# R goes through DRAM without its zeros and GpSimd spreads it by the block mask

## The chip, the cores and the metric

The kernel runs on one core of one Trainium2 chip. A core has TensorE (PE, matrix products, results in PSUM), VectorE (DVE), ScalarE (ACT), GpSimd (POOL) and SyncE (SP, whose queue issues most DMAs). The engines run side by side, each in its own order, and wait for one another by semaphores. The metric is the device time of one execution in microseconds (us); lower is better. Before the change the runs took 436.97 us (median of 3, 435.8 to 437.74).

## The reference

The input x has 16 batches of 256 tokens and 128 channels. One pre-norm layer is computed:

```
x = x + attention(layernorm(x))
    # 16 heads of 8 channels, 256 tokens
    q, k, v = projections; scores = (q.k + q.dist_emb[clip(r - l, -64, 8) + 64]) / sqrt(8)
    out = softmax(scores) v, then the output projection
x = x + ffn(layernorm(x))
    # 8 experts of 64 hidden units; each token goes to the expert with the largest logit
    xs = x * sigmoid(top logit) * mask_e; out += (xs w_up_e * silu(xs w_gate_e)) w_down_e
```

The term with dist_emb is the relative term: the score of query l and key r gets the product of q (of l) with a row of a table that depends on r - l alone.

## The kernel before

One batch is the unit of work, and a loop of 13 steps (written out, batches 2 to 14 as "i0") runs over them. In a step each engine works on several batches at once: the scores and exponentials of batch i0, the maxima of i1, the projections of i2, the layer norm of i3, the output projection and second norm of m1 = i0 - 1, the experts of m2, the result of m3. The function step_all of each engine writes out its order by hand. Batches 0 and 1, with the steps before the loop, and the last batch, behind it, have orders of their own.

**Scores.** They are made twice for each batch, once for the maxima (max_chunk, tile MX; VectorE reduces them, L1751) and once for the exponentials (score_chunk, tile SC; ScalarE takes them, L1126). Each time there are 16 chunks of 128 keys by 512 (16 heads by 32 queries). chunk multiplies keys K4 with queries Z (L561) and then adds the relative term: for every group of four queries the table TZ, shifted by four queries' place, times a moving tile R (L567). R has shape [128 partitions, 16 heads, 64 groups q, 4 places a]. Its partitions are four blocks of 32 rows, one for each place a inside the group; block a holds the query's channels at place a and zeros at the other three. So R is three quarters zeros.

**How R comes about for batches 2 to 15.** GpSimd cuts the projected queries and keys into two halves of 16 bits (QK16, function qk). ScalarE's spread_queries (L1169), twice a batch, copies the queries into QA with stride 4; QA was zeroed at the start (L1369) and its rows are one group longer than a row of queries, so that read without the last group each copy brings its zeros along. SyncE writes QA to the DRAM tensor turned_q (write_queries, two DMAs of 512 KB) and reads four blocks of it into R (load_r, four DMAs of 256 KB). There are three R buffers, two turned_q. PE waits for the four loads (semaphore s_r) ahead of a batch's first chunk for the maxima.

**SyncE's order in a step** is: two rows of the scaled maxima M into Z (load_m, L427), the store of a result, loads of x (XF, XB), then for batch i2 write_keys, write_flat, write_queries, load_keys, load_z (L443), load_r (L408).

**GpSimd's order** (its step_all): a wait for the products XM of VectorE for batch m2 (semaphore s_xm), rstd1(i3) (the first norm's factors, L2112 to L2117), attention(m1), hidden(m2), qk(i2), rstd2(m1), rows2(m1), rows1(i3), residual(i0), result(m3).

**ScalarE's order**: the last two exponentials of m1, experts, turned_x1, load_m, values, hidden_masks(m2), gates_scale(m2) (L1283, it waits for PE's gate and up products), gate_tanh, qk(i2), and then the exponentials of i0 with the other work between: norm1(i3) behind exponential 1, the two spread_queries(i2) behind 5 and norm2(m1), result(m3) (a copy of Y) behind 8.

**VectorE at a step's head**: statistics ln1_stats(i3), max_cut and max_scale(i0) (the maxima for M), ln1_aggregate(i3), masks(m2) (MK, L1900, eight comparisons of 256 elements), rows_mask(m2) (XM, L1912, four products of 1024 elements), then the turns of attention. PE's gate_up(m2, 0) waits for the first two XM, gate_up(m2, 1) for all four; on PE they come right behind pv(m1), the products of exponentials and values (L705).

## Time and profile before

| | before |
|---|---|
| runs, median of 3 | 436.97 us (435.8 to 437.74) |
| profiled execution, its own time | 438.22 us |
| its span | 436.4 us |
| TensorE busy | 399.6 us (92%) |
| VectorE busy | 360.1 us (83%) |
| ScalarE busy | 296.1 us (68%) |
| GpSimd busy | 182.7 us (42%) |
| bytes moved by DMA | 57.77 MB |
| chain that ended last, TensorE's share | 69% |

The profile is of one execution; its span is the time between the first and the last instruction, and the execution's own time is a little longer. Busy time is no measure of what an engine costs: matmuls overlap, and an engine off the critical path may be busy at no cost. "Idle before" names the time in which an engine did nothing just ahead of an instruction, and the releaser the instruction that seems to have ended it; "issue" stands where the profile shows no releaser. Lines (L561) are lines of the kernel, tiles are named without their buffer numbers.

### The profile page before, as it was taken

To read this page: it belongs to the slowest core of one execution; us is meant where nothing else is said; L and a number is where in the kernel's file an instruction comes from. 1 tells how busy PE (TensorE), PEld (TensorE's weight loads), DVE (VectorE), ACT (ScalarE), POOL (GpSimd) and SP (SyncE) were. 2 spreads that over 40 slices of the span, in tenths; PEclk is the share of its full clock that TensorE was granted. 3 is DMA by queue.
4 is the path that set the end of the run, shared out by engine and by line. 5 is a ranking of instruction groups with operands and counts; after the bars stand their busy time and mean duration, and the time that the engine had idled before them with its cause. 6 is when DMAs were issued, how large, how long until landed. Compare 5 with 4: busy or idle time off the path is not lost.

```text
span 436.4 us, 18822 instructions
## 1 busy us (share of the span) xinstructions
PE 399.6 (92%) x7840; PEld 352.8 (81%) x7840; DVE 360.1 (83%) x902; ACT 296.1 (68%) x606; POOL 182.7 (42%) x319
## 2 busy tenths in 40 slices
PE   8898878999999999999999999999999999899786
PEld 3787767798989798897979898888989888889635
DVE  4788458888888888888898888889888888898776
ACT  7555638696968768685968777686868686566321
POOL 4569416361725363543616263544527061321010
PEclk9999989999999999999999999999999999999989
DMA  7411936849292937667492927566574929200000
GB/s 252 133 27 32 246 59 207 139 146 188 92 238 71 238 75 221 108 205 141 142 204 68 246 85 213 108 205 118 184 151 138 197 63 237 49 5 26 4 13 26
DMA packets 84277, 57.77 MB, mean 132 GB/s; under 512 B 7776, under 2 KB 76256, under 8 KB 84064
## 3 DMA queue, kind: packets, MB, share of 16 engines
q1 hardware_dynamic: 82752, 56.50, 51.8%
q8 instruction: 62, 1.02, 1.0%
q10 hardware_dynamic: 1440, 0.06, 0.3%
q14 instruction: 23, 0.19, 0.2%
HBM read 31.31 MB, written 24.77 MB: 129 GB/s over the span
## 4 chain that ended last, share of the span: by engine, by line
PE 69%; ACT 12%; DVE 9%; issue 7%; POOL 2%; DMA 1%; POOLq 0%; DVEq 0%; ACTq 0%
PE MX L561 10%; PE SC L561 9%; PE PO L705 7%; PE SC L567 6%; PE BC L705 6%; ACT PT L1126 6%; PE MX L567 5%; PE BA L539 3%; DVE MXR L1751 3%; PE BA L541 3%; PE BA L540 3%; ACT X2F L1269 2%; ACT QA L1169 2%; PE PO L539 1%; PE PO L541 1%
## 5 line engine op out<-in xcount | busy, mean ns | idle before, releaser
L1751 DVE TRANSPOSE_TENSOR_REDUCE MXR<-MX 128x16 f32<-128x512 f32 x256 | 176.8, 705 | 31.4 <-PE MX L567 26.2
L1126 ACT ACTIVATE PT<-SC 128x512 f32<-128x512 f32 x248 | 146.0, 606 | 44.2 <-PE SC L567 34.6
L561 PE MATMUL MX<-Z,K 128*128 128x128 f16 (+1 forms) x1056 | 102.4, 217 | 12.6 <-issue 6.7
L561 PE MATMUL SC<-Z,K 128*128 128x128 f16 x992 | 96.3, 217 | 9.9 <-ACT PT L1126 9.9
L561 PEld LDWEIGHTS MX<-Z,K 128*128 128x128 f16 x1056 | 65.6, 97 | 19.8 <-issue 9.8
L561 PEld LDWEIGHTS SC<-Z,K 128*128 128x128 f16 x992 | 63.7, 98 | 12.8 <-ACT PT L1126 12.4
L567 PE MATMUL MX<-R,TZ 128*128 128x64 f16 x1354 | 69.7, 192 | 0.0
L567 PE MATMUL SC<-R,TZ 128*128 128x64 f16 x1270 | 65.3, 192 | 0.0
L567 PEld LDWEIGHTS MX<-R,TZ 128*128 128x128 f16 x1354 | 56.8, 97 | 0.0
L567 PEld LDWEIGHTS SC<-R,TZ 128*128 128x128 f16 x1270 | 53.3, 97 | 0.0
L2112 POOL TENSOR_SCALAR VE<-MV 128x2 f32<-128x2 f32 x16 | 3.6, 226 | 98.6 <-DVE XM L1912 89.1
L539 PE MATMUL BA<-W,XM 128*128 128x128 f16 x248 | 42.6, 220 | 0.0
L541 PE MATMUL BA<-W,XM 128*128 128x128 f16 x248 | 42.5, 219 | 0.0
L540 PE MATMUL BA<-W,XM 128*128 128x128 f16 x248 | 42.5, 219 | 0.0
L1912 DVE TENSOR_TENSOR XM<-X2T,MK 128x1024 f16<-128x1024 f16 x64 | 40.0, 685 | 2.1
L1283 ACT ACTIVATE GUF<-BA,RP 128x128 f32<-128x128 f32 x28 | 8.8, 364 | 36.7 <-PE BA L541 36.7
L705 PE MATMUL PO<-PT,VS 128*32 128x256 f32 x512 | 30.9, 381 | 2.8 <-ACT PT L1126 2.0
L539 PEld LDWEIGHTS BA<-W,XM 128*128 128x128 f16 x248 | 24.2, 98 | 6.7 <-issue 6.7
L705 PE MATMUL BC<-PT,VS 128*32 128x256 f32 x480 | 29.1, 379 | 0.0
L1312 ACT ACTIVATE MH<-MK 64x1024 f16<-64x1024 f16 x26 | 27.3, 1049 | 0.3
L705 PEld LDWEIGHTS PO<-PT,VS 128*32 128x32 f32 x512 | 18.0, 109 | 11.6 <-issue 5.9
L705 PEld LDWEIGHTS BC<-PT,VS 128*32 128x32 f32 x480 | 18.9, 110 | 7.0
(295 smaller groups left out, 891.8 us busy)
## 6 DMA issues: line engine op xcount, KB each, us to landing
turned_q<-QA SPq DMA_DIRECT2D x28, 512.0 KB, 4.2
R<-turned_q SPq DMA_DIRECT2D x56, 256.0 KB, 5.7
K<-wide_k SPq DMA_DIRECT2D x14, 384.0 KB, 5.6
flat_q<-QK SPq DMA_DIRECT2D x28, 128.0 KB, 2.0
Z<-flat_q SPq DMA_DIRECT2D x56, 64.0 KB, 3.6
wide_k<-QK SPq DMA_DIRECT2D x14, 192.0 KB, 2.0
XF<-in_x SPq DMA_DIRECT2D x16, 128.0 KB, 5.2
XB<-in_x SPq DMA_DIRECT2D x16, 128.0 KB, 4.8
```

Of the source, the lines that this page charges most:

```text
L539: mm(out_ap, stat(0), mov(0), start=start, stop=False, skip_group_check=True)
L540: mm(out_ap, stat(0), mov(1), start=False, stop=False, skip_group_check=True)
L541: return mm(out_ap, stat(1), mov(0), start=False, stop=stop, skip_group_check=True)
L561: last = mm(o[:, :, split:QR], keys_of, moving[:, :, split:QR], start=g == 0 and not split, stop=g == NG - 1 and not groups, skip_group_ch ...
L567: last = mm(outs[:, :, q - 8 * lb, :], TZ[:, at:at + P], rel[:, :, q, :], start=False, stop=q == groups[-1], skip_group_check=True)
L705: last = mm(pv_bank(bt, half)[32 * j:32 * j + 32, L * gg:L * gg + L], VS[bt.b % 3][:, rt, h, :], PT[:, rt, h, :], start=rt == 0, stop=rt = ...
L1126: copy(PT[:, rt, :, QR * lb:QR * lb + QR], score_bank(bt, n)[:, :].rearrange("p (h l) -> p h l", h=NH), ACT.Exp, scale=SCALE).then_inc(s_e ...
L1169: copy(QA[:, s, :, 0:L].rearrange("p a (x z) -> p a x z", z=4)[:, :, :, 0], QK16[:, s, 0:L].rearrange("p (x a) -> p a x", a=4), ACT.Copy). ...
L1283: last = copy(GUF[:, t, :, :].rearrange("p a i -> p (a i)"), BA[:, D * t:D * t + D], ACT.Copy, scale=RP1[:, t:t + 1])
L1312: copy(MH[rows, :, :], MK[rows, :, :].rearrange("p (e a) l -> p a e l", a=2)[:, a], ACT.Copy).then_inc(s_mh, 2)
L1751: v.tensor_reduce(MXR[:, rt, :].rearrange("p (j g b) -> p g j b", j=4, b=8)[:, :, :, lb], MX[n % 2][:, :].rearrange("p (h l) -> p h l", l= ...
L1912: last = v.tensor_tensor(XM[:, s, :, x], X2T[:, s:s + 1, x].to_broadcast([P, NE, P]), MK[:, :, x], ALU.mult)
```

## The change

The zeros of R no longer go through DRAM. spread_queries on ScalarE copies the queries to a QA without zeros, sorted by place a; turned_q and its DMAs have a quarter of the bytes (two of 128 KB, then four of 64 KB); the four loads go to a new tile RC [128, 16, 64], block a of the partitions holding place a. On GpSimd a new function relative_spread writes R from RC by four products, one for each place a: RC times column a of BLOCK (1 on the partitions of block a, 0 elsewhere), into every fourth element of R. PE waits for these four (s_rs) instead of the loads. RC has one buffer: load_r waits for the products of the batch before, and the products wait until PE has read R of three batches ago.

Four things move besides. GpSimd's step no longer begins with the wait for XM, and relative_spread(i2) stands at its end, with two calls ahead of the loop for batches 2 and 3. On ScalarE norm1(i3) stands ahead of gates_scale, the two spread_queries behind exponentials 4 and 5, result(m3) behind 12. On VectorE ln1_aggregate(i3) stands ahead of max_cut. ScalarE's zeroing of QA at the start is gone.

```
         QD = sb("QD", [P, NG, L], F16)
-        QFLAT = sb("QA", [P, 2 * 4 * (L + 1)], F16)
-        QA = QFLAT[:, :].rearrange("p (s a x) -> p s a x", s=2, a=4)
+        QA = sb("QA", [P, 2, 4, L // 4], F16)
+        RC = sb("RC", [P, NH, L // 4], F16)
         K4 = [sb(f"K4{p}", [P, NG, LK], F16) for p in range(3)]
...
         R = [sb(f"R{p}", [P, NH, L // 4, 4], F16) for p in range(3)]
...
         s_xb = [sem(f"s_xb{p}") for p in range(2)]
-        s_r = [sem(f"s_r{p}") for p in range(2)]
+        s_rc = [sem(f"s_rc{p}") for p in range(2)]
+        s_rs = sem("s_rs")
         s_qad = [sem(f"s_qad{p}") for p in range(2)]
...
         s_m = [sem(f"s_m{p}") for p in range(2)]
...
             def load_r(bt):
-                if (due := bt.by(-3).count(NCH, NCH)) is not None:
-                    sp.wait_ge(s_sc_full, due)
+                if bt.b > 2:
+                    sp.wait_ge(s_rs, bt.by(-3).count(4, 4))
                 sp.wait_ge(s_qad[bt.par], bt.by(-2).half(32, 32))
                 for a in range(4):
-                    sp.dma_start(R[bt.b % 3][32 * a:32 * a + 32, :, :, :].rearrange("p h q a -> p h (q a)"),
-                                 turned_q[bt.par].rearrange("(h c) r (a l) -> a (c r) h l", h=NH, a=4)[a]
-                                 ).then_inc(s_r[bt.par], 16)
+                    sp.dma_start(RC[32 * a:32 * a + 32, :, :],
+                                 turned_q[bt.par].rearrange("(h c) r (a x) -> a (c r) h x", h=NH, a=4)[a]
+                                 ).then_inc(s_rc[bt.par], 16)
...
                 if (due := bt.by(-4).half(64, 64)) is not None:
-                    sp.wait_ge(s_r[bt.par], due)
+                    sp.wait_ge(s_rc[bt.par], due)
                 sp.wait_ge(s_qa, bt.by(-2).count(2, 2))
...
                     sp.dma_start(turned_q[bt.par][:, r:r + 2, :],
-                                 QA[:, :, :, :].rearrange("p s a x -> p s (a x)")[:, :, 0:4 * L]
+                                 QA[:, :, :, :].rearrange("p s a x -> p s (a x)")
                                  ).then_inc(s_qad[bt.par], 16)
...
             def step_all(trip, u):
...
             for bt in (x0, x1):
-                sp.wait_ge(s_qzero, (1, 3)[bt.b])
+                sp.wait_ge(s_qzero, bt.b + 1)
                 sp.wait_ge(s_qd, bt.count(2, 2))
...
                     sp.dma_start(Z[bt.b][32 * j:32 * j + 32, j, :, :],
...
                     else:
-                        pe.wait_ge(s_r[bt.par], bt.by(-2).half(64, 64))
+                        pe.wait_ge(s_rs, bt.by(-2).count(4, 4))
                     if bt.b < 2:
...
                         pe.wait_ge(s_kf, bt.count(1, 1))
...
                     return
-                if bt.b == 2:
-                    act.wait_ge(s_qzero, 2)
-                elif s == 0:
+                if s == 0 and bt.b > 2:
                     act.wait_ge(s_qad[1 - bt.par], bt.by(-3).half(32, 32))
                 act.wait_ge(s_qk16, bt.count(2, s + 1))
-                copy(QA[:, s, :, 0:L].rearrange("p a (x z) -> p a x z", z=4)[:, :, :, 0],
+                copy(QA[:, s, :, :],
                      QK16[:, s, 0:L].rearrange("p (x a) -> p a x", a=4), ACT.Copy).then_inc(s_qa, 1)
...
             def load_m(bt):
...
                  WARM[:, 0:2].bitcast(F32).to_broadcast([P, 2 * NG * L]), ACT.Copy).then_inc(s_qzero, 1)
-            copy(QFLAT[:, :].bitcast(F32),
-                 WARM[:, 0:2].bitcast(F32).to_broadcast([P, 4 * (L + 1)]), ACT.Copy).then_inc(s_qzero, 1)
             copy(Z[1][:, :, :, :].rearrange("p j g l -> p (j g l)").bitcast(F32),
...
             act.wait_ge(s_cst, 32)
...
                 hidden_masks(m2)
+                norm1(i3)
                 gates_scale(m2)
...
                 exps(i0, 1)
-                norm1(i3)
                 exps(i0, 2)
...
                 exps(i0, 4)
+                spread_queries(i2, 0)
                 exps(i0, 5)
-                spread_queries(i2, 0)
+                spread_queries(i2, 1)
                 exps(i0, 6)
                 norm2(m1)
-                spread_queries(i2, 1)
                 exps(i0, 7)
                 exps(i0, 8)
-                result(m3)
                 exps(i0, 9)
...
                 weight_tanh(m1)
+                result(m3)
                 exps(i0, 13)
...
                 ln1_stats(i3)
+                ln1_aggregate(i3)
                 max_cut(i0)
                 max_scale(i0)
-                ln1_aggregate(i3)
                 masks(m2)
...
                 rows_mask(m2, 1)
...
+            def relative_spread(bt):
+
+                if not bt.there():
+                    return
+                if bt.b > 2:
+                    pool.wait_ge(s_sc_full, bt.by(-3).count(NCH, NCH))
+                pool.wait_ge(s_rc[bt.par], bt.by(-2).half(64, 64))
+                for a in range(4):
+                    g.tensor_scalar(R[bt.b % 3][:, :, :, a], RC[:, :, :], BLOCK[:, a:a + 1], 0.0,
+                                    ALU.mult, ALU.add).then_inc(s_rs, 1)
+
             g.memset(WARM[:, :], 0.0).then_inc(s_warm, 1)
...
             pool.wait_ge(s_half, 1)
...
                 i3, i2, i1, i0, m1, m2, m3 = [Batch(trip, u + k) for k in (3, 2, 1, 0, -1, -2, -3)]
-                if (due := m2.count(2, 2)) is not None:
-                    pool.wait_ge(s_xm, due)
                 rstd1(i3)
...
                 hidden(m2)
...
                 result(m3)
+                relative_spread(i2)
...
             rows1(x1)
...
             rows1(x3)
+            relative_spread(x2)
             attention(x0)
...
             rstd2(x0)
...
             residual(x1)
+            relative_spread(x3)
             run(pool, step_all)
...
             pool.wait_ge(s_gate, xp.count(4, 4))
...
     flat_q = nc.dram_tensor("flat_q", (2, P, 4, L), F16, kind="Internal").ap()
-    turned_q = nc.dram_tensor("turned_q", (2, P, 4, 4 * L), F16, kind="Internal").ap()
+    turned_q = nc.dram_tensor("turned_q", (2, P, 4, L), F16, kind="Internal").ap()
     build(nc, *args, wide_k, flat_q, turned_q, out)
...
     return r.results[0]["out_0"]
```

## Rows read from the trace of the kernel before

**Rows 1.** The page, part 1: busy us (share of the span) and instructions of each engine.
```profile
PE 399.6 (92%) x7840; PEld 352.8 (81%) x7840; DVE 360.1 (83%) x902; ACT 296.1 (68%) x606; POOL 182.7 (42%) x319
```

**Rows 2.** List of waits of PE: waiting line, releaser, total us, times, longest.
```profile
PE SC L561 <- ACT PT L1126: 9.9, 17, 0.7
PE MX L561 <- issue: 6.7, 9, 2.7
```

**Rows 3.** Timeline of PE: start us, us, line, tiles; in brackets idle before.
```profile
58.85 0.38 PE L561 MATMUL MX<-Z,K 128*128 128x128 f16 x4 [2.68 <-issue]
...
94.65 0.40 PE L561 MATMUL SC<-Z,K 128*128 128x128 f16 x4 [0.74 <-ACT PT L1126]
...
359.28 0.40 PE L561 MATMUL SC<-Z,K 128*128 128x128 f16 x4 [0.70 <-ACT PT L1126]
```

**Rows 4.** Timeline of ScalarE in one step of the loop, columns as before.
```profile
228.29 0.63 ACT L1283 ACTIVATE GUF<-BA,RP 128x128 f32<-128x128 f32 x2 [2.10 <-PE BA L541]
...
236.07 0.78 ACT L1169 ACTIVATE QA<-QK 128x256 f16<-128x256 f16 x1
...
237.94 0.77 ACT L1169 ACTIVATE QA<-QK 128x256 f16<-128x256 f16 x1
238.46 1.16 ACT L1126 ACTIVATE PT<-SC 128x512 f32<-128x512 f32 x2
```

**Rows 5.** SyncE's queue in that step; page part 6; one line's issues and landings.
```profile
238.78 1.93 SPq L465 DMA_DIRECT2D turned_q<-QA  x2
...
243.81 3.50 SPq L408 DMA_DIRECT2D R<-turned_q  x4
...
R<-turned_q SPq DMA_DIRECT2D x56, 256.0 KB, 5.7
...
L443 SPq DMA_DIRECT2D Z<-flat_q x56: 431/490/1582, 45.6 to 364.2; - x56
...
DMA to landing us min/median/max: 2.2/3.6/5.3
```

**Rows 6.** GpSimd's groups by line and shape: count, busy us, mean ns, idle before.
```profile
L2100 POOL TENSOR_SCALAR QK<-QKF 128x640 f16<-128x640 f32 x15 | 10.9, 724 | 6.8 <-ACT QKF L1226 6.8
L2212 POOL TENSOR_TENSOR R<-RTMP,SMALL 128x512 f16<-128x512 f16 x9 | 10.8, 1214 | 4.8 <-ACT RTMP L1291 4.7
...
L2100 POOL TENSOR_SCALAR X2N<-X2F 128x256 f16<-128x256 f32 x14 | 5.7, 408 | 19.0 <-ACT X2F L1269 18.3 <-DVE X2F L1526 0.7
```

**Rows 7.** Timeline at a step's head: VectorE, then PE, then GpSimd.
```profile
222.48 1.17 DVE L1900 TENSOR_SCALAR MK<-EID 128x256 f16<-128x256 f16 x8
223.79 2.50 DVE L1912 TENSOR_TENSOR XM<-X2T,MK 128x1024 f16<-128x1024 f16 x4
...
225.40 0.23 PE L539 MATMUL BA<-W,XM 128*128 128x128 f16 x1
...
226.38 0.23 POOL L2112 TENSOR_SCALAR VE<-MV 128x2 f32<-128x2 f32 x1 [8.28 <-DVE XM L1912]
...
227.75 0.20 POOL L2117 TENSOR_TENSOR NM<-VE,RS 128x2 f32<-128x2 f32 x1
```

**Rows 8.** VectorE and GpSimd side by side near the end, with one group's mean.
```profile
381.70 0.65 DVE L1784 TENSOR_TENSOR HM<-HT,MH 128x1024 f16<-128x1024 f16 x1
...
383.50 1.12 DVE L1784 TENSOR_TENSOR HM<-HT,MH 128x1024 f16<-128x1024 f16 x1
...
399.84 0.88 DVE L1765 TENSOR_SCALAR MH<-EID,SMALL 128x256 f16<-128x256 f16 x4
...
383.34 0.73 POOL L2157 TENSOR_TENSOR XBB<-XB,BO 128x256 f32<-128x256 f32 x1
384.02 1.19 POOL L2166 TENSOR_TENSOR Y<-Y,X 128x256 f32<-128x256 f32 x1
...
399.87 0.30 POOL L2127 TENSOR_SCALAR VE<-MV 128x2 f32<-128x2 f32 x1
...
L2127 POOL TENSOR_SCALAR VE<-MV 128x2 f32<-128x2 f32 x16 | 3.6, 223 | 1.0
```

More of the change, by code:

```diff
@@ L229, in build @@
         s_xb = [sem(f"s_xb{p}") for p in range(2)]
-        s_r = [sem(f"s_r{p}") for p in range(2)]
+        s_rc = [sem(f"s_rc{p}") for p in range(2)]
+        s_rs = sem("s_rs")
         s_qad = [sem(f"s_qad{p}") for p in range(2)]
@@ L403, in load_r @@
             def load_r(bt):
-                if (due := bt.by(-3).count(NCH, NCH)) is not None:
-                    sp.wait_ge(s_sc_full, due)
+                if bt.b > 2:
+                    sp.wait_ge(s_rs, bt.by(-3).count(4, 4))
                 sp.wait_ge(s_qad[bt.par], bt.by(-2).half(32, 32))
                 for a in range(4):
-                    sp.dma_start(R[bt.b % 3][32 * a:32 * a + 32, :, :, :].rearrange("p h q a -> p h (q a)"),
-                                 turned_q[bt.par].rearrange("(h c) r (a l) -> a (c r) h l", h=NH, a=4)[a]
-                                 ).then_inc(s_r[bt.par], 16)
+                    sp.dma_start(RC[32 * a:32 * a + 32, :, :],
+                                 turned_q[bt.par].rearrange("(h c) r (a x) -> a (c r) h x", h=NH, a=4)[a]
+                                 ).then_inc(s_rc[bt.par], 16)
             def load_keys(bt):
@@ L585, in max_chunk @@
                     else:
-                        pe.wait_ge(s_r[bt.par], bt.by(-2).half(64, 64))
+                        pe.wait_ge(s_rs, bt.by(-2).count(4, 4))
                     if bt.b < 2:
@@ L1163, in spread_queries @@
                     return
-                if bt.b == 2:
-                    act.wait_ge(s_qzero, 2)
-                elif s == 0:
+                if s == 0 and bt.b > 2:
                     act.wait_ge(s_qad[1 - bt.par], bt.by(-3).half(32, 32))
                 act.wait_ge(s_qk16, bt.count(2, s + 1))
-                copy(QA[:, s, :, 0:L].rearrange("p a (x z) -> p a x z", z=4)[:, :, :, 0],
+                copy(QA[:, s, :, :],
                      QK16[:, s, 0:L].rearrange("p (x a) -> p a x", a=4), ACT.Copy).then_inc(s_qa, 1)
@@ L1368, in _ @@
                  WARM[:, 0:2].bitcast(F32).to_broadcast([P, 2 * NG * L]), ACT.Copy).then_inc(s_qzero, 1)
-            copy(QFLAT[:, :].bitcast(F32),
-                 WARM[:, 0:2].bitcast(F32).to_broadcast([P, 4 * (L + 1)]), ACT.Copy).then_inc(s_qzero, 1)
             copy(Z[1][:, :, :, :].rearrange("p j g l -> p (j g l)").bitcast(F32),
@@ L1383, in step_all @@
                 hidden_masks(m2)
+                norm1(i3)
                 gates_scale(m2)
@@ L1388, in step_all @@
                 exps(i0, 1)
-                norm1(i3)
                 exps(i0, 2)
@@ L1393, in step_all @@
                 exps(i0, 4)
+                spread_queries(i2, 0)
                 exps(i0, 5)
-                spread_queries(i2, 0)
+                spread_queries(i2, 1)
                 exps(i0, 6)
                 norm2(m1)
-                spread_queries(i2, 1)
                 exps(i0, 7)
                 exps(i0, 8)
-                result(m3)
                 exps(i0, 9)
@@ L1407, in step_all @@
                 weight_tanh(m1)
+                result(m3)
                 exps(i0, 13)
@@ L2199, in qk, with relative_spread @@
                 cut(bt, QK16[:, 0, :], QK16[:, 1, :], QKF[:, :], s_qk16, 2, 0)
+            def relative_spread(bt):
+                if not bt.there():
+                    return
+                if bt.b > 2:
+                    pool.wait_ge(s_sc_full, bt.by(-3).count(NCH, NCH))
+                pool.wait_ge(s_rc[bt.par], bt.by(-2).half(64, 64))
+                for a in range(4):
+                    g.tensor_scalar(R[bt.b % 3][:, :, :, a], RC[:, :, :], BLOCK[:, a:a + 1], 0.0,
+                                    ALU.mult, ALU.add).then_inc(s_rs, 1)
             g.memset(WARM[:, :], 0.0).then_inc(s_warm, 1)
@@ L2226, in step_all @@
                 i3, i2, i1, i0, m1, m2, m3 = [Batch(trip, u + k) for k in (3, 2, 1, 0, -1, -2, -3)]
-                if (due := m2.count(2, 2)) is not None:
-                    pool.wait_ge(s_xm, due)
                 rstd1(i3)
@@ L2259, in _ @@
             rows1(x3)
+            relative_spread(x2)
             attention(x0)
@@ L2266, in _ @@
             residual(x1)
+            relative_spread(x3)
             run(pool, step_all)
@@ L2339 @@
     flat_q = nc.dram_tensor("flat_q", (2, P, 4, L), F16, kind="Internal").ap()
-    turned_q = nc.dram_tensor("turned_q", (2, P, 4, 4 * L), F16, kind="Internal").ap()
+    turned_q = nc.dram_tensor("turned_q", (2, P, 4, L), F16, kind="Internal").ap()
     build(nc, *args, wide_k, flat_q, turned_q, out)
```

13 lines of the change are left out of this document (7 added, 6 removed).

## The prediction

> **What bounds the kernel now.** I read the page's busy shares first: the reader is to see TensorE (PE) at 92% and GpSimd (POOL) at 42% [rows 1]. So time is what PE works plus the holes in its row. The list of waits, cut to PE, is next. Two of its lines lead and both touch this change: score chunks that wait for an exponential of ScalarE (9.9 us in 17 waits), and chunks for the maxima with no visible releaser, "issue" (6.7 us in 9) [rows 2]. The timeline of PE then shows where. The first is one hole of about 0.7 us in each step of the loop, twelve of them from 94.65 to 359.28 us (a period of 264.63 / 11 = 24.06 us), always at the same score chunk. The second stands at the first chunk for the maxima of a batch, which waits for the four loads of R: 2.68 us for batch 2 [rows 3], and the other eight of the nine share 6.7 - 2.68 = 4.0 us.
>
> The ScalarE timeline explains the first hole: between two exponentials stand the two QA copies and norm2, and the exponential at 238.46 us is the one that the score chunk waits for [rows 4]. SyncE's queue explains the second: turned_q is written from 238.78, R is loaded from 243.81 for 3.50 us, and an R load lands 5.7 us after its issue [rows 5]: the last at some 243.81 + 3.50 + 5.7 = 253, when the next step wants it.
>
> **The gains.** ScalarE first. With the QA copies ahead of exponentials 5 and 6, the second begins where the first does now (236.07 instead of 237.94), so the exponential at 238.46 begins 0.52 us earlier: it loses one copy (237.94 to 238.46) from in front of it [rows 4]. Bounds: 0 if another engine is late at once, 0.70 if the hole goes whole. I take 0.52, twelve times: -6.2 us. norm1 moves into the idle 2.10 us before the gate scaling at 228.29 [rows 4]; that hides it, as long as GpSimd has its rstd1 done in time. The copy of the result moves to a place before exponential 13 where ScalarE waits for PE anyway; GpSimd's result, and with it the store and the spread, come later by that, but before RC has landed. The aggregation on VectorE goes in front of a wait: nothing. One zeroing of ScalarE less at the start lies in ScalarE's idle time: nothing.
>
> R next. Each half of turned_q is now 128 KB instead of 512, RC 64 KB a load instead of 256. The write follows QA: 238.78 - 1.87 = 236.9. Behind it on SyncE's queue stand K, four Z and four RC, at about 0.49 us an issue [rows 5]: 236.9 + 0.9 + 0.5 + 2.0 = 240.4, last RC issue at 241.9. An RC load has a Z load's bytes, whose landing takes 2.2 us at best [rows 5]; I take 2.2, since the queues then carry much less, and get 244.1. The other end is R's 5.7 of now: 247.6. So PE's waits for R go: 4.0 us for the eight, and for batch 2 some 2.0 of 2.68 (the output projection waits soon after): -6.0 us. SyncE is freed earlier, so load_m, behind R on its queue, is earlier too; no wait ends on it now.
>
> Of the short runs a page speaks otherwise: the Trainium skill, "DMA: Bandwidth & Descriptors", Specifications, says that below 512 bytes a transfer falls off line rate. RC's runs are 128 bytes, R's were 512. No row here has a 128-byte run in bulk. By the page the landing would go toward the late end, which is the third rival below; by the Z row it is 244.1.
>
> **The cost.** Four products on GpSimd per batch, 1024 elements each. Its TENSOR_SCALAR takes 724 ns for 640 elements and 408 for 256, so 0.823 ns an element and 408 + 768 x 0.823 = 1040 ns [rows 6]; back to back I count 1.02. Four are 4.1 us. The near bound is that; the far one is GpSimd's two-input product into R, 1214 ns for 512 elements [rows 6], so about 2.3 us each for 1024, 9 us in all. The output has a step of 8 bytes, which no GpSimd row has; I stay with 1.04, the row of the same instruction. As work alone the products are free: GpSimd is idle 8.28 us at this place [rows 7].
>
> But that idle time is a wait which the change deletes: GpSimd held back until VectorE's four XM products were done [rows 7]. What the two do to one another stands in rows. GpSimd's XBB ran from 383.34 to 384.07; VectorE's HM (two inputs in SBUF, 1024 elements, like XM) began at 383.50 and took 1.12 instead of the 0.65 at 381.70; GpSimd's next, Y, began at 384.02 and took 1.19 against XBB's 0.73 [rows 8]. So one waits for the other to end, and they take turns: HM lost 0.47, 0.10 less than XBB had left. A product of 1.02 costs VectorE 0.92.
>
> Do the mask instructions MK take part? MH at 399.84 has their kind and shape. GpSimd's two-element op beside it took 0.30 against a mean of 0.223 [rows 8]: it waited for one MH and got its turn between two. I let MK take turns too. The bounds: MK's eight stand aside wholly, or they wait for a product each.
>
> Here the Trainium skill goes further ("SBUF — State Buffer", Who interferes with whom): a fast two-port tensor_scalar of VectorE takes the pair of ports which it shares with GpSimd, for the whole instruction, and whoever issued first blocks the other. By it MK waits for whole products, the forecast; where the page is read for XM alone, the second rival. The rows show the turn with a two-element op only.
>
> When: MK stands at 222.48 and XM at 223.79 [rows 7]; a period on, less the 0.52 gained, MK begins at 246.0. The spread begins at 244.1 (GpSimd's own result is done before): products at 244.1, 245.1, 246.1, 247.2. The second still runs at 246.0 (0.14), the third and fourth cost 0.92 each: MK and so XM are 1.96 us late. PE waits for the first two XM before the experts' matmuls: those end at 223.79 + 1.25 = 225.04 and PE goes on at 225.40 [rows 7], so at most 0.36 of slack, of which I take 0.3. PE loses 1.66 a step. Bounds: 0 (the spread is through before MK) and 3.4 (all four behind MK's start). It happens wherever a spread stands before a step's head, thirteen times (batches 3 to 15): +21.6 us. Behind the spread on GpSimd queue rstd1, attention, hidden and qk, and ScalarE's norm1 waits for rstd1. The spread ends near 248.2 and with VectorE's turns (some 0.15 each for four MK) below 249; rstd1 takes 1.57 (226.38 to 227.95 [rows 7]) and norm1's two activations of 128 columns less than two exponentials of 512, 1.16 [rows 4]. That is 251.7, before the gate scaling at 228.29 + 24.06 = 252.35: hidden, with 0.6 to spare.
>
> **Sum.** -6.2 - 6.0 + 21.6 = +9.4. The profiled execution took 438.2 us (span 436.4): 447.6. The median of the runs lies 1.2 lower: 446.4, say 446.5.
>
> **Rivals.** *The spread collides with nothing that PE feels* (VectorE keeps its turn, or RC lands a microsecond or two sooner): 438.2 - 12.2 - 1.2 = 425. For it: VectorE's instructions follow each other without gaps. Against: HM of 383.50 lost its place to GpSimd, and GpSimd got in between two MH. 0.10.
>
> *Only XM takes turns, MK does not*: the products end at 248.2, XM begins at 247.3 and loses 0.9, less 0.3 of slack 0.6; 13 x 0.6 = 7.8; 438.2 - 12.2 + 7.8 - 1.2 = 432.6. For it: XM's like, HM, has the clear row, MK's only a small one. This is the faster side: it decides when less than 0.94 us a step (12.2 / 13) is lost. 0.20.
>
> *RC lands late* (247.6, short runs or full queues): the products then cut into XM itself, and the spread ends near 252.5 with XM's turns. rstd1 then ends at 254.1, norm1 by 255.2, and the gate scaling behind it on ScalarE is up to 2.9 late, of which the exponentials' slack hides little. I price it at 2.5 a step: 13 x 2.5 = 32.5; 438.2 - 12.2 + 32.5 - 1.2 = 457. For it: 5.7 us is what R takes now. Against: 512 KB less per half on the queues. 0.15.
>
> *The products take 2.3 us each*: the spread runs to 253, and five or more microseconds of it lie behind MK's start: above 490. Only GpSimd's two-input row speaks for it. 0.05.
>
> **How the numbers follow.** Forecast 0.50. Its own range is 438 to 456 (a spread half a microsecond sooner or one later). What a measurement can't tell from no change is 0.5%, 434.8 to 439.2. Faster: 0.10 + most of 0.20 = 0.28. The same: 0.11, from the near end of the forecast and the second rival. Slower: 0.61. The range, 428 to 460, leaves out the first rival, the products of 2.3 us and the ends of the others.
>
> **What would show it.** In the profile after: the four products in the list of groups near 1.04 us (longer where they wait); the start of the first, near 1.9 us before MK; MK and XM longer than their 1.17 and 2.50, and PE idle before the experts' first matmul; the 0.70 before the score chunk down to 0.2; no "issue" wait at the first chunk for the maxima. I am wrong if PE's row shows no hole ahead of the experts, or if the period falls under 23.5 us. If norm1 or the gate scaling waits for GpSimd, it is the third rival.

## The result, and the profile after

The changed kernel takes 552.1 us (median of four runs, 545.8 to 557.2), the kernel before 437.4 beside it: 1.251 times as long, interval 1.240 to 1.262. (The ratio leaves out two of the four runs, 555.5 and 557.2, which lie 1.5% or more above the fastest; differences below are taken from the mean of the other two, 547.3, and the profiled one took 545.8.) The forecast was 446.5, range 428 to 460. It is wrong by about 101 us, in the direction that it named.

The page of the kernel after, part 1, then its groups of instructions (busy us, mean ns of one | idle before) for the products, MK, XM and the experts' first matmul:

```profile
PE 425.1 (78%) x7840; PEld 378.9 (70%) x7840; DVE 454.3 (84%) x902; ACT 290.6 (53%) x605; POOL 335.0 (62%) x375
...
L2206 POOL TENSOR_SCALAR R<-RC,SMALL 128x1024 f16<-128x1024 f16 x56 | 152.3, 2840 | 32.0 <-DMA RC<-turned_q 32.0
...
L540 PE MATMUL BA<-W,XM 128*128 128x128 f16 x248 | 62.7, 271 | 81.6 <-DVE XM L1909 81.6
...
L1897 DVE TENSOR_SCALAR MK<-EID 128x256 f16<-128x256 f16 x120 | 74.4, 733 | 1.6 <-ACT EID L1300 1.6
L1909 DVE TENSOR_TENSOR XM<-X2T,MK 128x1024 f16<-128x1024 f16 x64 | 68.9, 1132 | 2.1
```

TensorE's share fell from 92% [rows 1] to 78%, although it issues the same 7840 matmuls. GpSimd has 335 us of work instead of 183: its 56 products take 2840 ns each, where the forecast had 1040. VectorE has the same 902 instructions and is busy 454 us instead of 360: it was given no work, its M, MK and XM only last longer. This is the line to learn from: an engine that gains busy time without gaining instructions is held up inside them (VectorE, below) or runs slower (TensorE, whose busy time rises from 399.6 to 425.1).

TensorE's waits (total us, times, longest), to be held against [rows 2]:

```profile
PE BA L540 <- DVE XM L1909: 81.6, 21, 8.4
PE MX L562 <- issue: 12.1, 3, 6.6
...
PE SC L562 <- ACT PT L1127: 1.1, 4, 0.4
```

The wait for ScalarE's exponential, 9.9 us before, is down to 1.1, and the nine waits for R's loads are gone. The three "issue" waits now stand each at a first chunk for the maxima, 0.1 to 0.2 us behind the end of a spread (6.62 us at 62.35, behind products that end at 62.25). So chunks for the maxima still wait, now for the products themselves. What came besides is one wait, 81.6 us, of the experts' matmuls for XM.

A step's head, as [rows 7] showed it before: GpSimd, VectorE, TensorE (start, us, idle before in brackets), and one line's instructions in that stretch (ns min/median/max):

```profile
241.04 10.21 POOL L2206 TENSOR_SCALAR R<-RC,SMALL 128x1024 f16<-128x1024 f16 x4 [1.74 <-DMA RC<-turned_q]
...
241.32 2.37 DVE L1886 TENSOR_SCALAR M<-MN 128x32 f16<-128x32 f32 x1
243.32 8.01 DVE L1897 TENSOR_SCALAR MK<-EID 128x256 f16<-128x256 f16 x8
251.47 2.50 DVE L1909 TENSOR_TENSOR XM<-X2T,MK 128x1024 f16<-128x1024 f16 x4
...
242.61 1.94 PE L706 MATMUL BC<-PT,VS 128*32 128x256 f32 x32
252.91 0.27 PE L540 MATMUL BA<-W,XM 128*128 128x128 f16 x1 [8.37 <-DVE XM L1909]
...
L1897 DVE TENSOR_SCALAR MK<-EID x8: 208/420/2486, 243.3 to 248.9; 128x256 f16<-128x256 f16 x8
```

The spread runs from 241.04 to 251.25. VectorE's M, an operation on 32 elements that took 0.18 before, takes 2.37; the eight MK take 8.01 instead of 1.17, with a longest of 2.49. M's 2.2 us of wait and some 6.8 in the MK (8.01 - 1.17) make 9.0 us, four waits for the better part of a product each. When the products are over, XM runs at its old 2.50, and TensorE has stood still for 8.37 us. Over the thirteen steps the hole ahead of the experts' first matmul is 1.3 to 8.4 us, shorter where the spread begins behind MK's start.

There is a second loss, which the list of waits doesn't show. TensorE's stretches (us, busy time and count of PE, PEld, DVE, ACT, POOL, granted clock, DMA share, GB/s):

```profile
243.00:252.90 9.90, 1.55 (x31) 0.80 (x21) 9.77 (x12) 1.84 (x3) 9.67 (x8) 0.75 0.15 41
252.90:256.10 3.20, 3.19 (x31) 3.20 (x32) 3.10 (x7) 1.53 (x3) 0.52 (x1) 0.50 0.00 0
...
259.00:262.00 3.00, 3.00 (x71) 3.00 (x69) 2.35 (x5) 2.36 (x6) 1.84 (x4) 1.00 0.02 5
```

After standing nearly idle (1.55 us busy in 9.90), TensorE comes back at a granted clock of 0.50, the level of 1.2 GHz, with 31 of the experts' matmuls in 3.20 us; by 259.00 it is back at 1.00, with other matmuls. (At 1.00 the experts' matmuls go 49 in 2.70 us, shown below under "Is it the clock?".) So the matmuls that the hole holds up then run at half speed too: over the whole kernel the experts' take 271 ns in the mean, 220 before.

The parts add up. The kernel with next to no products (first experiments below) has a span of 422.6, with 396.1 of PE busy time. After has 544.0, 121.4 more: 80.5 in the wait for XM, 12.1 in "issue", 29.0 in PE busy time (425.1 - 396.1), together 121.6.

### The profile page after: what moved, and what is told of

It reads as the page before. It is cut to its first block, busy times and chain, and to the rows that moved or that the text cites. A ratio compares the mean times of both kernels' runs of the same rounds, so it can differ in the third digit from the quotient of the medians.

```text
span 544.0 us, 18888 instructions
## 1 busy us (share of the span) xinstructions
PE 425.1 (78%) x7840; PEld 378.9 (70%) x7840; DVE 454.3 (84%) x902; ACT 290.6 (53%) x605; POOL 335.0 (62%) x375
## 4 chain that ended last, share of the span: by engine, by line
PE 40%; DVE 22%; issue 12%; POOL 11%; SPq 6%; ACT 5%; DMA 4%; DVEq 0%; POOLq 0%; ACTq 0%
DVE MK L1897 11%; POOL R L2206 8%; PE MX L562 7%; PE SC L562 6%; PE MX L568 4%; PE SC L568 4%; DVE XM L1909 4%; DVE MXR L1748 3%; DMA RC<-turned_q 3%; PE BA L540 2%; SPq L444 2%; PE BA L542 2%; PE BA L541 2%; ACT PT L1127 2%; SPq L409 1%
## 5 line engine op out<-in xcount | busy, mean ns | idle before, releaser
L2206 POOL TENSOR_SCALAR R<-RC,SMALL 128x1024 f16<-128x1024 f16 x56 | 152.3, 2840 | 32.0 <-DMA RC<-turned_q 32.0
L1127 ACT ACTIVATE PT<-SC 128x512 f32<-128x512 f32 x248 | 143.5, 597 | 48.5 <-PE SC L568 43.5
L540 PE MATMUL BA<-W,XM 128*128 128x128 f16 x248 | 62.7, 271 | 81.6 <-DVE XM L1909 81.6
L562 PE MATMUL MX<-Z,K 128*128 128x128 f16 (+1 forms) x1056 | 103.9, 219 | 21.9 <-issue 12.1
L540 PEld LDWEIGHTS BA<-W,XM 128*128 128x128 f16 x248 | 31.0, 125 | 90.6 <-issue 81.6
L562 PEld LDWEIGHTS MX<-Z,K 128*128 128x128 f16 x1056 | 67.1, 98 | 28.2 <-DVE MXR L1748 13.7
L1897 DVE TENSOR_SCALAR MK<-EID 128x256 f16<-128x256 f16 x120 | 74.4, 733 | 1.6 <-ACT EID L1300 1.6
L1909 DVE TENSOR_TENSOR XM<-X2T,MK 128x1024 f16<-128x1024 f16 x64 | 68.9, 1132 | 2.1
L541 PE MATMUL BA<-W,XM 128*128 128x128 f16 x248 | 63.0, 273 | 0.0
L542 PE MATMUL BA<-W,XM 128*128 128x128 f16 x248 | 62.8, 273 | 0.0
L1311 ACT ACTIVATE MH<-MK 64x1024 f16<-64x1024 f16 x26 | 27.4, 1054 | 45.8 <-DVE MK L1897 45.4
L1257 ACT ACTIVATE XNF<-XF,NM,RS 128x128 f32<-128x128 f32 x26 | 11.4, 485 | 45.5 <-POOL NM L2114 45.4
L1685 DVE SCALAR_TENSOR_TENSOR GS<-GE,GUF 128x128 f32<-128x128 f32 x15 | 5.1, 338 | 31.9 <-ACT GE L1361 31.9
L542 PEld LDWEIGHTS BA<-W,XM 128*128 128x128 f16 x248 | 31.6, 127 | 0.0
```

Source lines behind the costliest of these rows:

```text
L540: mm(out_ap, stat(0), mov(0), start=start, stop=False, skip_group_check=True)
L541: mm(out_ap, stat(0), mov(1), start=False, stop=False, skip_group_check=True)
L542: return mm(out_ap, stat(1), mov(0), start=False, stop=stop, skip_group_check=True)
L562: last = mm(o[:, :, split:QR], keys_of, moving[:, :, split:QR], start=g == 0 and not split, stop=g == NG - 1 and not groups, skip_group_ch ...
L1127: copy(PT[:, rt, :, QR * lb:QR * lb + QR], score_bank(bt, n)[:, :].rearrange("p (h l) -> p h l", h=NH), ACT.Exp, scale=SCALE).then_inc(s_e ...
L1311: copy(MH[rows, :, :], MK[rows, :, :].rearrange("p (e a) l -> p a e l", a=2)[:, a], ACT.Copy).then_inc(s_mh, 2)
```

## Experiments

Three ways to a loss of this size had to be told apart: each product is dearer than its row; the products and VectorE shut one another out; or the gains didn't come. The last two runs try the forecast at its own assumptions.

**What a product costs, by itself.** The kernel before, with nine forms of GpSimd's product at its end, twice each, after all other engines have finished. Its whole time means nothing. (The code is shortened here, with remarks put in.)

```
+ g.tensor_scalar(R[1][:, :, :, 0], near, BLOCK[:, 0:1], 0.0, mult, add)    # 1024 elements, out with a step of 4 elements
+ g.tensor_scalar(R[1][:, :, :, 1], near, 1.0, 0.0, mult, add)              # constant for the column
+ g.tensor_scalar(pairs[:, :, :, 0], near, BLOCK[:, 0:1], 0.0, mult, add)   # out with a step of 2
+ g.tensor_scalar(dense, near, BLOCK[:, 0:1], 0.0, mult, add)               # out without a step
...
+ g.tensor_scalar(dense, wide, BLOCK[:, 0:1], 0.0, mult, add)               # the same from float32
...
+ g.tensor_tensor(R[0], near spread over 4, BLOCK spread, mult)             # all four in one, 4096 elements
```

> The kernel before, with nine forms of GpSimd's product run twice each after everything else is done, on tiles no longer in use; its total time says nothing. Each of 1024 elements, but the last of 4096. Theory step (the output's step of 8 bytes makes the product slow): the forms that write every fourth element take 2.4 to 2.5 us, whatever they read and multiply by, the contiguous ones about 1.04. Rival column (the factor read per partition from BLOCK is slow): the forms with the column take 2.5, those with a constant 1.04, contiguous or not. Rival input (16-bit input is slower than the 32-bit input of the rows that I priced by): 2.4 for every form that reads 16 bits, 1.04 for those that read 32. The single product with two inputs over 4096 elements should take 4096 x 1.92 + 180 = 8.0 us by all three.

GpSimd's timeline of that run (start, us of both instructions of a form):

```profile
433.48 5.15 POOL L2278 TENSOR_SCALAR R<-RTMP,SMALL 128x1024 f16<-128x1024 f16 x2 [16.08 <-DVE Y L1656]
438.73 4.99 POOL L2279 TENSOR_SCALAR R<-RTMP 128x1024 f16<-128x1024 f16 x2
443.82 2.90 POOL L2280 TENSOR_SCALAR R<-RTMP,SMALL 128x1024 f16<-128x1024 f16 x2
446.81 2.34 POOL L2281 TENSOR_SCALAR R<-RTMP,SMALL 128x1024 f16<-128x1024 f16 x2
...
453.78 2.34 POOL L2284 TENSOR_SCALAR R<-PT,SMALL 128x1024 f16<-128x1024 f32 x2
...
461.29 14.82 POOL L2286 TENSOR_TENSOR R<-RTMP,SMALL 128x4096 f16<-128x4096 f16 x2
```

The first two rows against the fourth settle it. Written with a step of 8 bytes, two products take 5.15 us, nearly 2.6 each; written without a step 2.34, 1.17 each at most, which is close to the forecast's 1.04. With 4 bytes they take 2.90. The column costs little (5.15 against 4.99), the type of the input nothing (2.34 both times). So nearly all of the first miss, 1.4 of the 1.5 us, is the price of the output's step, and it was charged with nothing else running. The single product over 4096 elements takes 7.4 us, less than the 8.0 expected.

**The products without the step.** R stored so that a product writes without a gap; TensorE then picks its four values from four places.

```
-R = [sb(f"R{p}", [P, NH, L // 4, 4], F16) ...]
+R = [sb(f"R{p}", [P, 4, NH, L // 4], F16) ...]
-    g.tensor_scalar(R[bt.b % 3][:, :, :, a], RC, ...)
+    g.tensor_scalar(R[bt.b % 3][:, a, :, :], RC, ...)
```

> The changed kernel with R laid out as [4 places, 16 heads, 64 groups], so that each product writes 1024 elements in a row; TensorE then reads its moving tile with a step. Theory step: the products fall from 2.44 us alone to about 1.04, four are 4.2 us instead of 10; they begin about half a microsecond before the masks MK, so VectorE loses 4 x 0.92 - 0.5 = 3.2 us a step and TensorE 2.9: 13 x 2.9 = 38 us less 12.2 of gain on 438.2, so 455 to 470. Rivals column and input: products stay near 2.5 us and the time near 546 to 552. A further cost would be TensorE's: if matmuls with R take over 193 ns in the mean, the strided moving tile is dear.

It took 635.5 us, 1.458 times the kernel before (1.451 to 1.465). Both named outcomes missed. The products did fall, but TensorE took the cost over:

```profile
L568 PE MATMUL MX<-R,TZ 128*128 128x64 f16 x1354 | 179.5, 286 | 0.0
...
L2206 POOL TENSOR_SCALAR R<-RC,SMALL 128x1024 f16<-128x1024 f16 x56 | 61.7, 1120 | 2.2 <-DMA RC<-turned_q 2.2
```

The products take 1120 ns. The 64-column matmul over R takes 286 ns, where the kernel before and after have 192 or 193, and there are 2624 of them. That is a price for reading R with gaps, paid on the engine that sets the time. What the products alone would cost cannot be read from this run.

**The change with next to no products.** Each of the four writes two elements; all waits, copies and transfers stay. (In this run, and in those below with shortened products, GpSimd also zeroes the third R at the start.)

```
-    g.tensor_scalar(R[bt.b % 3][:, :, :, a], RC[:, :, :], BLOCK[:, a:a + 1], ...)
+    g.tensor_scalar(R[bt.b % 3][:, 0, 0:2, a], RC[:, 0, 0:2], BLOCK[:, a:a + 1], ...)
```

> The changed kernel with each of the four products cut to two elements; most of R is left as it was (zeros at the start), so the relative term is left out. All DMAs, waits and the reordered engines stay. Theory turns (the loss is the time in which GpSimd's products and VectorE's masks exclude one another): without the products nothing is lost and both gains show, 422 to 430 us, with no hole ahead of the experts. Rival rest (the short DMAs, the moved norm or the dropped wait cost something of their own): 436 us or more.

423.9 us, ratio 0.972 (0.969 to 0.975). TensorE's row and its wait for XM:

```profile
PE 396.1 (94%) x7840; PEld 352.2 (83%) x7840; DVE 363.1 (86%) x902; ACT 289.3 (68%) x605; POOL 212.2 (50%) x376
...
PE BA L540 <- DVE XM L1909: 1.1, 1, 1.1
```

The wait of 81.6 us is 1.1, VectorE is back at 363 us. So the whole loss hangs on the products' work, and everything else in the change gains 12.7 us (436.6 - 423.9), against the forecast's 12.2.

**ScalarE's reordering alone.** The kernel before, with its R as it was; only the QA copies and the result move.

```
                 exps(i0, 4)
+                spread_queries(i2, 0)
                 exps(i0, 5)
-                spread_queries(i2, 0)
+                spread_queries(i2, 1)
                 exps(i0, 6)
                 norm2(m1)
-                spread_queries(i2, 1)
...
-                result(m3)
...
                 weight_tanh(m1)
+                result(m3)
```

> The kernel before, R with its zeros through DRAM, and only this part of the change: the two query copies behind exponentials 4 and 5, the copy of the result behind the weight's tanh. norm1 stays. Theory hole (the copies ahead of the exponential make TensorE's 0.7 us hole, and an earlier write of R ends the waits for R): 6 us from the hole and 4 to 5 from R, 425 to 429 us. Rival next (another wait takes the hole's place, the maxima's for one): 433 to 437.

427.0 us, ratio 0.979 (0.976 to 0.982). This beats both kernels. Its waits, against [rows 2]:

```profile
PE MX L561 <- issue: 1.8, 2, 1.5
...
PE SC L561 <- ACT PT L1126: 1.3, 4, 0.4
```

Nearly all of both holes is gone with R still at 256 KB a load: the wait for R went from 6.7 to 1.8 us without a byte less, where the QA copies, and so the write of turned_q, come sooner. (The run moves the copy of the result too; the two moves were not taken apart.) The change with next to no products is 3.1 us faster than this (427.0 - 423.9).

**Half of the products.** Two of the four; the waits count two instead of four.

```
-                for a in range(4):
+                for a in range(2):
```

> The changed kernel with two of the four products of a batch (a = 0 and 1); the elements of a = 2 and 3 stay as they were, so part of the relative term is left out. Theory (each product 2.5 us, VectorE's M, MK and XM wait while they run, and TensorE's clock falls behind its hole): the spread lasts 4.9 us from about MK's start, XM is some 4.4 to 4.7 late, the hole ahead of the experts is 4 to 5 us instead of 8.4; thirteen times, over the 424 of the kernel with products of two elements, 480 without and up to 515 with the slow clock. Rival (the loss does not come from the products' length but from the waiting for RC and the order): 540 or more. Rival (products under some length fit into slack): under 445.

491.8 us, ratio 1.125 (1.123 to 1.128), inside the theory's range. GpSimd, VectorE and TensorE at one step's head:

```profile
216.04 5.20 POOL L2208 TENSOR_SCALAR R<-RC,SMALL 128x1024 f16<-128x1024 f16 x2 [2.01 <-DMA RC<-turned_q]
...
216.17 5.63 DVE L1897 TENSOR_SCALAR MK<-EID 128x256 f16<-128x256 f16 x8
...
223.41 0.27 PE L540 MATMUL BA<-W,XM 128*128 128x128 f16 x1 [4.13 <-DVE XM L1909]
```

Half of the products, half of the hole in this step: 4.13 instead of 8.37. In all the wait for XM is 48.9 us instead of 81.6, and the time 68 of 123 us over the kernel with next to no products (491.8 - 423.9, 547.3 - 423.9).

**The deleted wait, put back.** The change took out a wait that held GpSimd back until VectorE's XM was done. It may be that this alone did the harm. Here it stands ahead of the products; `due` counts the XM of the step's head that comes next.

```
                 pool.wait_ge(s_rc[bt.par], bt.by(-2).half(64, 64))
+                if due is not None:
+                    pool.wait_ge(s_xm, due)
                 for a in range(4):
```

> The changed kernel with the deleted wait put back: GpSimd starts the spread of a batch only when VectorE's four XM of the step's head are done. Theory (turns between the products and VectorE): MK and XM are back at 1.2 and 2.5 us and the hole ahead of the experts goes, but four products of 2.5 us from XM's end end some 10 us later, and the first chunk for the maxima and, behind rstd1 and norm1, the gate scaling wait for them instead, 7 to 9 us a step: 515 to 560. Rival (the deleted wait alone cost the time, the products are hidden when they start late): under 440.

555.8 us, ratio 1.273 (1.270 to 1.276): no better than the change, at 1.251. A step's head, and TensorE's largest wait:

```profile
244.69 1.18 DVE L1897 TENSOR_SCALAR MK<-EID 128x256 f16<-128x256 f16 x8
246.01 2.50 DVE L1909 TENSOR_TENSOR XM<-X2T,MK 128x1024 f16<-128x1024 f16 x4
...
248.70 9.70 POOL L2208 TENSOR_SCALAR R<-RC,SMALL 128x1024 f16<-128x1024 f16 x4 [6.14 <-DVE XM L1909]
...
PE MX L562 <- issue: 95.7, 13, 8.0
```

Kept apart, MK and XM take 1.18 and 2.50 us, as in [rows 7]: it is running side by side with the products that stretches them. But the 9.7 us of products then end at 258.4, and the first chunk for the maxima waits for them, 95.7 us in thirteen waits. Ten microseconds of products were hidden in neither of the two orders.

**Is it the clock?** The hole filled: 34 matmuls on zeros, 7.5 us, ahead of the experts.

```
                 pv(m1, 1)
+                if i0.there() and m2.there():
+                    pe.wait_ge(s_tr, i0.count(NCH, NCH))
+                    for _ in range(34):
+                        mm(MX[1][:, :], WARM[:, 0:P], WARM[:, :], start=True, stop=True)
                 gate_up(m2, 0)
```

> The changed kernel with 34 matmuls of 512 columns on zeros, into a bank that is free there, on TensorE between PV and the gate_up of the experts: they take 7.3 us at full clock and fill its hole. Theory: the experts' matmuls are slow (5.1 us for both halves instead of 2.7, granted clock 0.50 at their start) only because TensorE stood still ahead of them; filled, they are back at 2.7 and each step loses 2.4 to 2.6 us less, 515 to 527 in all. Rival: they are slow because VectorE and GpSimd write SBUF beside them, or the period is set by the VectorE and GpSimd chain, which takes back what TensorE gains: 540 to 556.

538.5 us, ratio 1.233 (1.231 to 1.236). The experts' matmuls after the fill, and the granted clock just behind one:

```profile
L540 PE MATMUL BA<-W,XM 128*128 128x128 f16 x248 | 42.5, 219 | 9.0 <-DVE XM L1913 9.0
...
219.50:222.20 2.70, 2.68 (x49) 2.70 (x50) 2.65 (x5) 1.53 (x3) 0.53 (x1) 1.00 0.02 6
```

The matmuls are back at 219 ns and the clock at 1.00, beside the same work of VectorE: it was the standstill that slowed them. The time missed my range, though: 8.8 us came back (547.3 - 538.5), not 29. The two profiles show where the rest went. TensorE's busy time without the fills is some 399 us (496.6 less 13 x 7.51), so about 26 of the 29 us are back in it. But the fills and what is left of the wait for XM take 106.6 us (97.6 + 9.0), 25 more than the wait of 81.6 in whose place they stand: the fill is longer than the hole was in eight of the thirteen steps of the kernel after (five of them under 3.8 us).

**The rest of the reordering.** Kernel before with all moves of the change (norm1, the aggregation, and the wait for XM taken out, besides ScalarE's two).

```
                 hidden_masks(m2)
+                norm1(i3)
                 gates_scale(m2)
...
                 ln1_stats(i3)
+                ln1_aggregate(i3)
                 max_cut(i0)
...
-                if (due := m2.count(2, 2)) is not None:
-                    pool.wait_ge(s_xm, due)
```

> The kernel before with all of the change's reordering and nothing of its R: QA copies, result, norm1, the aggregation, and the wait for XM taken out. Theory: the QA copies and the result carry the gain (427.0 for these alone); norm1 moves into idle time and the rest is free, so 424 to 428.5, not to be told from 427. Rival: norm1 ahead of the gate scaling makes that wait for GpSimd's rstd1: 430 or more.

429.5 us, ratio 0.984 (0.982 to 0.986): a microsecond over the theory's range and half of one under the rival's. The interval overlaps that of the two moves alone (0.976 to 0.982) by a hair; the other moves give nothing. With the same order of work, then, the smaller R and products of two elements are 5.6 us faster (429.5 - 423.9).

**The forecast at its own price.** Each product over 24 of 64 groups of queries, so that one takes about 1.04 us.

```
-    g.tensor_scalar(R[bt.b % 3][:, :, :, a], RC[:, :, :], BLOCK[:, a:a + 1], ...)
+    g.tensor_scalar(R[bt.b % 3][:, :, 0:24, a], RC[:, :, 0:24], BLOCK[:, a:a + 1], ...)
```

> The changed kernel with each of its four products over 24 of the 64 groups of queries (384 elements instead of 1024), so that one takes about the 1.04 us of the forecast; the rest of R stays as it was, and part of the relative term is left out. Theory (the price was one miss, the start another: the spread begins with M and MK, not 1.9 us ahead of them, and TensorE's clock falls behind a hole): 4.2 us of products hold XM back by 3.5 to 4.2 us, a hole of 3.2 to 3.9 us thirteen times over the 424 of the kernel without products, and part of the slow clock: 468 to 490. Rival (the price was the only miss): 440 to 452, the forecast.

462.3 us, ratio 1.058 (1.054 to 1.062): between the two expectations, and in neither. TensorE waits 22.5 us for XM in all, not the 3.2 to 3.9 a step that I expected. One reason can be read from two successive steps, GpSimd against VectorE:

```profile
207.50 5.66 POOL L2208 TENSOR_SCALAR R<-RC,SMALL 128x384 f16<-128x384 f16 x4 [3.23 <-DMA RC<-turned_q]
232.32 4.55 POOL L2208 TENSOR_SCALAR R<-RC,SMALL 128x384 f16<-128x384 f16 x4 [2.12 <-DMA RC<-turned_q]
...
206.41 1.19 DVE L1897 TENSOR_SCALAR MK<-EID 128x256 f16<-128x256 f16 x8
207.73 3.56 DVE L1909 TENSOR_TENSOR XM<-X2T,MK 128x1024 f16<-128x1024 f16 x4
232.32 3.65 DVE L1897 TENSOR_SCALAR MK<-EID 128x256 f16<-128x256 f16 x8
236.10 2.85 DVE L1909 TENSOR_TENSOR XM<-X2T,MK 128x1024 f16<-128x1024 f16 x4
```

Where RC lands late (the step of 207.50), MK runs free (1.19) and XM takes the turns. The hole ahead of the experts is then 0.20 us, where the other step has 2.46; but at 217.95 TensorE waits 2.35 us for VectorE's reduction of the maxima (MXR), and the other step has no such wait. So in these two steps the loss is moved and hardly smaller. Over the twelve steps from 101 us on the spread begins 0.2 us behind MK in the mean, between 1.0 ahead and 1.3 behind: the start is not a constant of the kernel.

**The same, with the forecast's start.** RC made sooner.

```
                 exps(i0, 3)
+                spread_queries(i2, 0)
+                spread_queries(i2, 1)
                 turned_h(m2)
...
-                    write_flat(nxt2)
                     write_queries(nxt2)
+                    write_flat(nxt2)
                     load_keys(nxt2)
-                    load_z(nxt2)
                     load_r(nxt2)
+                    load_z(nxt2)
```

> As the run with products of about 1 us, and RC made earlier: ScalarE's two QA copies ahead of its copy of the turned hidden, and on SyncE's queue the write of turned_q ahead of flat_q's and RC ahead of Z. Theory: the spread begins 1.2 to 2 us sooner against M, and each of these microseconds is one less in the hole: 1 to 2 us a step off the other run, so 440 to 470, near the forecast where the lead reaches 1.9 us. Rival (the start does not matter, as VectorE's turn comes whenever GpSimd works): within 5 us of the other run. Rival (the QA copies ahead bring back ScalarE's hole of 0.7 us before a score chunk): 9 us of the gain are lost.

449.1 us, ratio 1.029 (1.026 to 1.032). One step's head:

```profile
222.85 4.10 POOL L2208 TENSOR_SCALAR R<-RC,SMALL 128x384 f16<-128x384 f16 x4
...
224.89 1.07 DVE L1886 TENSOR_SCALAR M<-MN 128x32 f16<-128x32 f32 x1
225.59 2.17 DVE L1897 TENSOR_SCALAR MK<-EID 128x256 f16<-128x256 f16 x8
227.90 2.50 DVE L1909 TENSOR_TENSOR XM<-X2T,MK 128x1024 f16<-128x1024 f16 x4
```

Four products in 4.10 us; the spread begins 2.74 us ahead of MK here, 1.8 in the mean of the twelve steps from 99 us on (forecast: 1.9). The time comes out 2.6 us from the forecast of 446.5.

The time is in the theory's range, but not by its way. TensorE's two longest waits, in the run before and in this one:

```profile
PE BA L540 <- DVE XM L1909: 22.5, 19, 2.8
PE MX L562 <- DVE MXR L1748: 12.5, 15, 2.4
...
PE BA L540 <- DVE XM L1909: 23.2, 15, 2.3
PE MX L562 <- DVE MXR L1748: 6.2, 17, 1.0
```

The wait for XM is no shorter. Within the twelve steps of this run a longer lead over MK does go with a shorter hole (1.23 us at a lead of 2.74, 1.69 to 1.83 at 1.8, 1.96 to 2.27 at 0.8 to 1.1); in the other run the late starts had moved part of that loss to the wait for the maxima, and this is what falls, by 6.3 us. TensorE's busy time falls by 5.4 (408.4 to 403.0). Together they are about the difference of the spans, 460.8 and 449.8. The run also moves the QA copies and SyncE's order, so not all of it need be the start.

## Why the prediction was wrong, step by step

**The step that failed: the price of a product.** The forecast took 1.04 us from GpSimd rows of the same instruction [rows 6], saw that "the output has a step of 8 bytes, which no GpSimd row has", and stayed with 1.04. Alone it costs 2.5 to 2.6, in the kernel 2.84 with its waits. Of the miss of 100.8 us, some 85 go with it (547.3 with full products, 462.3 with products of about 1 us in the same order of work). The far bound of 2.3 us with "above 490" was worked out and given 0.05, since only a two-input row spoke for it. That weighing was the fault: what set the price was the output's step, and the choice fell on the nearest row by name, none of whose outputs had one. A row with that step stood in the text. ScalarE's QA copy writes 256 elements at 8 bytes' step in 0.78 us [rows 4]; the change stores them without, and the same copy, from the same input, of the kernel after reads

```profile
L1168 ACT ACTIVATE QA<-QK 128x256 f16<-128x256 f16 x28 | 12.1, 434 | 0.0
```

434 ns. Before the result this could not be compared so, and the copy reads with a step as well; but 0.78 us for 256 elements, when an exponential of 512 takes 0.58 (two in 1.16 [rows 4]), was a sign that a step can be dear on this chip. It should have moved the forecast, or at least a good part of its chance, to the far bound.

The Trainium skill ("SBUF — State Buffer", Door 1: The DMA port swizzle) has SBUF in lines of 16 bytes, asks for at least two hits in a line for full bandwidth, and has steps of up to eight bf16 values for free. GpSimd's outputs here, also of two bytes a value, don't agree: at two hits a line (8 bytes' step) two products took 5.15 us, at four (4 bytes) 2.90, without a step 2.34. Whether the engine or the memory sets that price, no run separates. TensorE's reading of R does not speak against it: four neighbours of 2 bytes at a time, 193 ns; one by one from four places, 286.

**The start of the spread.** Forecast 1.9 us ahead of MK; in the step shown it is 0.3 ahead of M, with which VectorE's turns begin. Where the products hold nothing up (two elements each), it is 0.2 behind MK in the mean of the twelve steps from 98 us on. SyncE's queue ahead of the step shown and, last, the landings of RC, against [rows 5]:

```profile
232.22 1.45 SPq L466 DMA_DIRECT2D turned_q<-QA  x2
...
236.28 3.00 SPq L409 DMA_DIRECT2D RC<-turned_q  x4
...
DMA to landing us min/median/max: 2.0/2.4/3.6
```

From the write of turned_q to the spread I summed 7.2 us (236.9 to 244.1); in this step it is 8.82, and over the thirteen steps 8.1 to 10.6, 9.2 in the mean. The landing has a small part in that, 2.4 us in the median for 2.2, so RC's short runs did not push it to the late end of 5.7. More of it is the chain of issues: to the end of RC's issues the sum has 5.5 us, and here it is 7.06, of which RC's four issues take 3.00 for 2.0. The two runs with short products differ by some 13 us (462.3 - 449.1); that is the price of the late start at most, and it shows not in the wait for XM, where the forecast had it, but in the wait for the maxima and in busy time.

**The clock.** Not in the forecast at all. Over the kernel with next to no products, PE busy time grows by 29 us in the kernel after, 12.3 in the run of 462.3 (408.4 - 396.1) and 6.9 in that of 449.1 (403.0 - 396.1). The holes need not be long: in the run of 462.3 the granted clock was 0.50 from 81.1 to 84.0, behind a hole of 2.77 us; in that of 449.1 it was 1.00 from 105.5 to 108.0, behind one of 1.74.

**The wait for the spread.** The sum takes PE's waits for R as gone. Without the products they are, but behind products of full length three first chunks for the maxima wait 12.1 us for the spread.

**What held.** The mechanism: products and MK take turns, an instruction each. The rule of the Trainium skill ("SBUF — State Buffer", Who interferes with whom) that a two-port tensor_scalar and GpSimd shut one another out for a whole instruction agrees with MK's longest of 2.49 us, and with M, 32 elements in 2.37. XM, too, takes turns when the spread falls on it (3.56 instead of 2.50). The gains: ScalarE's hole 9.9 to 1.1 us, and 423.9 with next to no products where the sum gives 425. Norm1: it does wait for GpSimd's rstd1 behind the longer spread (45.4 us in six waits of ScalarE), but none of TensorE's waits names it. And with price and start about as assumed, 449.1 for 446.5. There the wait for XM is 23.2 us where the sum has 21.6, and the four steps with a lead of 1.8 us have holes of 1.69 to 1.83 where it has 1.66 for 1.9. The clock's 6.9 us are in no term, so part of the nearness of the total is chance.

The other rivals: "collides with nothing" is excluded by the MK rows, "only XM takes turns" too; "RC lands late" had the landing wrong (2.4 us, not 5.7), but a spread that begins no sooner than MK nearly right; "2.3 us each" came nearest, with 2.5 to 2.6, though by the output's step and not by the row of two inputs that spoke for it.

## What to carry to other kernels

Price an operation on its access pattern before its name: when the only rows at hand have dense operands and yours has a step, take the far bound as the likely one, and look at rows of other engines for what the step does. Work moved to an engine that shares a path with a busy one is paid for twice, in its own time and in the other's, and a removed wait may have been what kept them apart; putting it back doesn't help when the work has no place. When a change has two halves, ask for each alone: two moves on ScalarE gave three quarters of what there was to gain (436.6 - 427.0, 9.6 of 12.7 us), and the quarter of the bytes could bring 3 to 6 us more at best, with products that cost next to nothing.

## What the runs showed of the hardware

- GpSimd's product over 1024 16-bit elements: 1.1 to 1.2 us written densely, 1.45 at 4 bytes' step, 2.5 to 2.6 at 8 bytes'; a two-input product over 4096 elements 7.4 us (14.82 for two), less than four stepped ones.
- TensorE's 64-column matmul: 193 ns with the moving values in groups of four neighbours, 286 with each by itself.
- A tensor_scalar of VectorE over 32 elements (0.18 us) took 2.37 beside a GpSimd product of 2.6: the price of that turn is the other's length, not its own.
- ScalarE's copy of 256 16-bit elements, read with a step: 778 ns written at 8 bytes' step, 434 written densely.
- After a hole of 8.37 us TensorE's granted clock was 0.50 in the 3.2 us that followed; the experts' matmuls of 128 columns took 271 ns in the mean of that kernel, 219 with the holes filled.
